# Gated attention with two heads in TensorE's row halves, and one ring of three PSUM banks for maxima and transposes

### What is the reference?

```python
logf = jax.nn.log_sigmoid(x @ Wf.T + bf)
c = jnp.cumsum(logf, axis=1).transpose(0, 2, 1)
scores = einsum('bihd,bjhd->bhij', q, k) * scale
scores = scores + c[:, :, :, None] - c[:, :, None, :]
scores = where(causal, scores, -inf)
p = softmax(scores)
attn = einsum('bhij,bjhd->bihd', p, v)
```

### What does the change do?

In segment B the operands have 64 rows per head instead of 86: 48 data, 10 constant, 3 gate, 3 maximum. Heads 0 and 1 of a group lie in partitions 0 to 63, heads 2 and 3 in 64 to 127, in the same slots. Consecutive pass-1 blocks alternate between the halves; pass 2 works on pairs (0, 2) and (1, 3). A causal mask, until now one product with the 128-row identity, becomes two products with 64 rows, of 128 and 64 columns. The transposes of outputs and maxima of all three attention segments lose bank 7 as their own, and it joins banks 0 and 1 in one ring of three for maxima and transposes. The masks are loaded as bf16 pieces.

```diff
+P1_RING = (0, 1, 7)
-                per = CHUNK // n if CHUNK // n != 3 else 2
-                for h0 in range(0, GH, per):
-                    PASS1.append((half, n, h0, per, t, t // 4 == half))
+            per_tile = GH * rows // P
+                    per = min(CHUNK // n, per_tile)
+                    for slot in range(0, per_tile, per):
+                        for side in range(P // rows):
+                            PASS1.append((half, n, side, slot, per, t, t // 4 == half))
-        p1_bank = lambda i: i % 6 if i < START else (i - START) % 2
+            p1_bank = lambda i: i % 6 if i < START else P1_RING[(i - START) % 3]
             def p1_before(i):
-            return max((j for j in range(max(0, i - 8), i) if p1_bank(j) == p1_bank(i)), default=-1) + 1
+                return max(i - 2, START) if i >= START else max(i - 5, 0)
+            pl.pairs = [(0, 1), (2, 3)] if rows == WHOLE else [(0, 2), (1, 3)]
...
-            gate_row = data + PAD
-            m_row = gate_row + 3 if gates else data
+            m_row = rows - 3 if gates else data
+            gate_row = m_row - 3
+            pad = gate_row - data
...
+                def ring_bank():
+                    i = n1[0]
+                    n1[0] += 1
+                    if p1_before(i):
+                        pe.wait_ge(p1_free, p1_before(i))
+                    return p1_bank(i)
...
                     for h in range(per):
-                        mm = pe.matmul(bank[:, h, :], aug_q[0:rows1, s, h0 + h, t * P:(t + 1) * P],
-                                       aug_k[0:rows1, s, h0 + h, half * CHUNK:half * CHUNK + n],
+                        mm = pe.matmul(bank[:, h, :], aug_q[r0:r0 + rows1, s, slot + h, t * P:(t + 1) * P],
+                                       aug_k[r0:r0 + rows1, s, slot + h, half * CHUNK:half * CHUNK + n],
                     if masked:
-                        mm = pe.matmul(bank[:, :, n - P:n], idb[:], mask_q.unsqueeze(1).to_broadcast([P, per, P]),
+                        for r in range(sides):
+                            later = masks[r0:r0 + rows, 1, r, r * rows:P]
+                            mm = pe.matmul(bank[:, :, n - P + r * rows:n], masks[r0:r0 + rows, 0, r, :],
+                                           later.unsqueeze(1).to_broadcast([rows, per, P - r * rows]),
...
-                        if j >= 4 * c:
-                            mm = pe.matmul(ps[:, bank, 0:P], idb[:], mask_k, start=False, stop=True)
+                    mm = scores(0)
+                    if sides == 1 and j >= 4 * c:
+                        mask(0, 0)
+                    mm = scores(1)
+                    if j >= 4 * c:
+                        for r in range(sides):
+                            for a in ((1,) if sides == 1 else (0, 1)):
+                                mm = mask(a, r)
...
                 def turn_out(g, c):
-                    if n_misc[0]:
-                        pe.wait_ge(misc_free, n_misc[0])
-                    n_misc[0] += 1
+                    bank = ring_bank()
...
+                for side in range(sides):
+                    r0, at = side * rows, h0 + side * per_tile
+                            if sides > 1:
+                                one = src(0)[part].rearrange("e h t -> e (h t)")
+                                sp.dma_start(flat(aug_q[r0 + r * d:r0 + (r + n) * d, s, :, :]),
+                                             one.unsqueeze(0).to_broadcast([n, d, per_tile * SEQ]))
...
-  attention_segment("attB", {"kind": "attn", "w": wA}, 8, wB, ffn=True, q_scale=8.0 ** -0.5, gates=True),
+  attention_segment("attB", {"kind": "attn", "w": wA}, 8, wB, ffn=True, q_scale=8.0 ** -0.5, gates=True, rows=HALF_ROWS),
```

More of the change, by code:

```diff
@@ L50 @@
 RUNS = [(0, 3), (3, 2), (5, 1)]
-PAD = 32
+WHOLE, HALF_ROWS = 128, 64
+P1_RING = (0, 1, 7)
 RING = 8192
@@ L139, in build @@
         idb = sb("idb", [P, P], BF16)
-        masks = sb("masks", [P, 2 * P], BF16)
-        mask_q = masks[:, 0:P]
-        mask_k = masks[:, P:2 * P]
+        masks_whole, masks_half = (sb(f"masks{rows}", [P, 3, P // rows, P], BF16) for rows in (WHOLE, HALF_ROWS))
         onesf = sb("onesf", [P, 2])
@@ L958, in build @@
[L958 to L991, removed]
-        p1_bank = lambda i: i % 6 if i < START else (i - START) % 2
-        def p1_before(i):
-            return max((j for j in range(max(0, i - 8), i) if p1_bank(j) == p1_bank(i)), default=-1) + 1
-        def attention(ph, name, d, w, before, ffn, scale=1.0, q_scale=None, rope=False, bias=False, gates=False):
+        class Plan:
+            pass
@@ new lines, in plan, with p1_before @@
+        def plan(rows):
+            per_tile = GH * rows // P
+            PASS1 = []
+            for half in range(2):
+                for t in range(4 * half, TILES):
+                    n = min(P * (t + 1) - CHUNK * half, CHUNK)
+                    per = min(CHUNK // n, per_tile)
+                    for slot in range(0, per_tile, per):
+                        for side in range(P // rows):
+                            PASS1.append((half, n, side, slot, per, t, t // 4 == half))
+            PASS2 = [(c, j) for c in range(CHUNKS) for j in range(4 * (c + 1))]
+            AHEAD, TURN_LAG = 0.17, 3
+            width = [(c + 1) * CHUNK - max(c * CHUNK, j * P) for c, j in PASS2]
+            ends = [(sum(width[:k]) + width[k] * (i + 1) / 4) / sum(width) for k in range(len(PASS2)) for i in range(4)]
+            DEAL = [[[] for _ in range(4)] for _ in PASS2]
+            EARLY = 0
+            for b in range(len(PASS1)):
+                due = (b + 1) / len(PASS1) - AHEAD
+                ahead = 1 if due > 0 else 2
+                EARLY += ahead == 2
+                at = min(i for i, e in enumerate(ends) if e > due + ahead - 1 - 1e-9)
+                DEAL[at // 4][at % 4].append((ahead, b))
+            last = max(i for i in range(4 * len(PASS2)) if (1, len(PASS1) - 1) in DEAL[i // 4][i % 4])
+            TURN_MAX = last + TURN_LAG
+            JOBS = [(a, dt, c) for dt in range(KD) for c in range(CHUNKS) for a in range(2)]
+            FIRST = len(JOBS) // KD
+            ORDER = [("qk", 0)]
+            for n in range(1, len(JOBS) + 1):
+                ORDER += [("qk", n)] if n < len(JOBS) else []
+                ORDER += [("rot", n - 1)]
+                if n >= 2 and n != FIRST + 1:
+                    ORDER.append(("rem2", n - 2))
+                ORDER.append(("rem1", n - 1))
+                if n == FIRST or n == len(JOBS):
+                    ORDER.append(("rem2", n - 1))
+                ORDER += {4: [("v", 0)], 5: [("v", 1), ("v", 2)], 6: [("v", 3)], 7: [("v", 4)], 8: [("v", 5)]}.get(n, [])
+            rest = [("v", 6), ("v", 7)]
+            for b in range(len(PASS1)):
+                ORDER.append(("max", b))
+                if b % 3 == 2 and rest:
+                    ORDER.append(rest.pop(0))
+            START = len(PASS1) + EARLY
+            p1_bank = lambda i: i % 6 if i < START else P1_RING[(i - START) % 3]
+            def p1_before(i):
+                return max(i - 2, START) if i >= START else max(i - 5, 0)
+            pl = Plan()
+            pl.rows, pl.per_tile, pl.masks = rows, per_tile, masks_whole if rows == WHOLE else masks_half
+            pl.PASS1, pl.PASS2, pl.DEAL, pl.EARLY, pl.TURN_MAX = PASS1, PASS2, DEAL, EARLY, TURN_MAX
+            pl.JOBS, pl.FIRST, pl.ORDER, pl.START, pl.p1_bank, pl.p1_before = JOBS, FIRST, ORDER, START, p1_bank, p1_before
+            pl.pairs = [(0, 1), (2, 3)] if rows == WHOLE else [(0, 2), (1, 3)]
+            return pl
@@ new lines, in attention @@
+        def attention(ph, name, d, w, before, ffn, scale=1.0, q_scale=None, rope=False, bias=False, gates=False, rows=WHOLE):
+            pl = plan(rows)
+            sides, per_tile, masks = P // rows, pl.per_tile, pl.masks
+            PASS1, PASS2, DEAL, EARLY, TURN_MAX = pl.PASS1, pl.PASS2, pl.DEAL, pl.EARLY, pl.TURN_MAX
+            JOBS, FIRST, ORDER, START, p1_bank, p1_before = pl.JOBS, pl.FIRST, pl.ORDER, pl.START, pl.p1_bank, pl.p1_before
+            used = SLOTS * per_tile * SEQ // 2
+            mparts = mparts_sb[:].rearrange("p (s r n) -> p s r n", s=sides, r=3)
+            aug_q, aug_k = (a[:, 0:used].bitcast(BF16).rearrange("p (s h t) -> p s h t", s=SLOTS, h=per_tile)
+                            for a in (arena_q, arena_k))
@@ L1017, in attention @@
             placed = [sem(f"placed{s}") for s in range(2)]
-            filled, p1_ready, p1_max, mp_ready, turned, misc_free, mT_ready = (
-                sem(s) for s in ("filled", "p1_ready", "p1_max", "mp_ready", "turned", "misc_free", "mT_ready"))
+            filled, p1_ready, p1_free, mp_ready, turned, mT_ready = (
+                sem(s) for s in ("filled", "p1_ready", "p1_free", "mp_ready", "turned", "mT_ready"))
             p2_ready, exp_done, pv_done, u_ready, normed, chain, clean = (
@@ L1045, in attention @@
             g_rem = g_log
-            last = 2 * SEQ * (SLOTS - 1)
```

(129 more changed lines are left out.)

34 lines of the change are left out of this document (13 added, 21 removed).

### What did one profiled run look like?

One profiled execution on the slowest core, in us unless ns is written; L12 is line 12 of the kernel. 1 busy time (PEld: TensorE's weight loads), 2 busy tenths in 40 slices (PEclk: granted clock), 3 DMA queues, 4 the chain that ended last, 5 costly groups with the idle time before them and its releaser, 6 DMA issues. The chain is left out here.

```text
span 2189.2 us, 31568 instructions
## 1 busy us (share of the span) xinstructions
PE 1881.5 (86%) x11664; PEld 1031.1 (47%) x11664; DVE 1467.1 (67%) x3002; ACT 1058.1 (48%) x1825; POOL 159.0 (7%) x137
## 2 busy tenths in 40 slices
PE   7677999789999897997776899978999988799777
PEld 5533437434444563436462343743444466343556
DVE  6768836478885457848766783547888545783876
ACT  5333563425666441565343256342566644256534
POOL 0310000000000000004131000000000000000413
PEclk9778999969999997998988799996999999699898
DMA  6037000331110116100013600043110012700001
GB/s 208 26 71 123 3 7 36 89 75 30 18 17 2 41 43 118 17 1 1 6 43 90 107 2 19 23 89 75 32 17 17 2 41 50 120 8 1 0 9 41
DMA packets 48994, 94.17 MB, mean 43 GB/s; under 512 B 9864, under 2 KB 42296, under 8 KB 43384
## 3 DMA queue, kind: packets, MB, share of 16 engines
q1 hardware_dynamic: 48832, 92.07, 19.5%
HBM read 67.70 MB, written 23.56 MB: 42 GB/s over the span
## 5 line engine op out<-in xcount | busy, mean ns | idle before, releaser
L1375 DVE TENSOR_REDUCE mx<-ps 128x1 f32<-128x512 f32 (+3 forms) x1216 | 749.8, 660 | 164.1 <-PE ps L1171 102.1
L1354 ACT ACTIVATE probs<-ps 128x1024 f32<-128x1024 f32 (+3 forms) x768 | 587.4, 810 | 348.6 <-PE ps L1190 247.4
L1167 PE MATMUL ps<-arena_k,arena_q 83*128 83x512 bf16 (+7 forms) x1536 | 477.0, 361 | 68.1 <-DMA arena_k<-parts_scratch 27.9
L1187 PE MATMUL ps<-arena_q,arena_k 99*128 99x512 bf16 (+7 forms) x1536 | 401.7, 331 | 14.9 <-ACT probs L1354 7.4
L1167 PEld LDWEIGHTS ps<-arena_k,arena_q 96*128 96x128 bf16 (+1 forms) x1536 | 140.9, 104 | 434.1 <-DVE mx L1375 312.7
L1206 PE MATMUL ps<-probs,v_aug 128*9 128x512 f32 (+7 forms) x3072 | 322.3, 492 | 0.0
L1187 PEld LDWEIGHTS ps<-arena_q,arena_k 99*128 99x128 bf16 (+1 forms) x1536 | 149.8, 99 | 143.4 <-ACT probs L1354 57.1
L1190 PE MATMUL ps<-masks,idb 128*128 128x128 bf16 x1024 | 202.8, 223 | 0.0
L1171 PE MATMUL ps<-masks,idb 128*128 128x128 bf16 (+2 forms) x704 | 190.4, 270 | 0.0
L672 ACT ACTIVATE sd<-var 128x1 f32<-128x1 f32 x144 | 29.2, 203 | 229.0 <-DVE var L625 229.0
L1405 DVE RECIPROCAL rec<-ps 128x16 f32<-128x16 f32 x64 | 16.1, 251 | 158.0 <-PE ps L1217 158.0
(11 more groups left out here) (179 smaller groups left out, 2933.8 us busy)
## 6 DMA issues: line engine op xcount, KB each, us to landing
parts_scratch<-attn_tok SPq DMA_DIRECT2D x36, 384.0 KB, 3.1
arena_q<-parts_scratch SPq DMA_DIRECT2D x96, 128.0 KB, 7.3
wL_lo<-wlo_scratch SPq DMA_DIRECT2D x4, 2144.0 KB, 7.8
arena_k<-parts_scratch SPq DMA_DIRECT2D x16, 384.0 KB, 6.8
arena_q<-parts_scratch SPq DMA_DIRECT2D x96, 64.0 KB
parts_scratch<-un SPq DMA_DIRECT2D x12, 384.0 KB, 3.0
arena_k<-parts_scratch SPq DMA_DIRECT2D x16, 256.0 KB, 8.6
arena_k<-parts_scratch SPq DMA_DIRECT2D x32, 128.0 KB, 9.7
```

The source lines that it names most:

```text
L1167: mm = pe.matmul(bank[:, h, :], aug_q[0:rows1, s, h0 + h, t * P:(t + 1) * P], aug_k[0:rows1, s, h0 + h, half * CHUNK:half * CHUNK + n], st ...
L1187: mm = pe.matmul(ps[:, bank, 0:N], aug_k[0:rows2, s, h, j * P:(j + 1) * P], aug_q[0:rows2, s, h, q0:q0 + N], start=True, stop=(j < 4 * c))
L1354: act.activation(probs[:, i % 4, :, 0:N], ps[:, b:b + 2, 0:N], ACT.Exp, scale=scale).then_inc(exp_done, 1)
L1375: dve.tensor_reduce(mx[:, g % 2, half, t, h0:h0 + per], ps[:, p1_bank(i), 0:per * n].rearrange("p (h n) -> p h n", h=per), AX, ALU.max).th ...
```

### How long did it take before?

| | |
|---|---|
| time, median of 3 | 2194.54 us |
| profiled execution: its own time, span | 2190.88 us, 2189.2 us |
| TensorE (PE) busy | 1881.5 us, 86% |
| VectorE (DVE) busy | 1467.1 us, 67% |
| ScalarE (ACT) busy | 1058.1 us, 48% |
| maxima of pass 1 (L1375, DVE), 1216 | 749.8 us |
| exponentials (L1354, ACT), 768 | 587.4 us |
| score products of pass 1 (L1167, PE), 1536 | 477.0 us |
| score products of pass 2 (L1187, PE), 1536 | 401.7 us |
| value products (L1206, PE), 3072 | 322.3 us |
| mask products (L1190, L1171, PE), 1728 | 202.8 + 190.4 us |

### Did it help?

Run time went down by 3.2%.

The changed kernel takes 2120.34 us (median of 4 runs, 2119.31 to 2125.34), the kernel before 2193.32 us; the ratio is 0.9677, with a 95% interval of 0.9661 to 0.9694. It is 73 us faster. The profiled execution took 2125.34 us with a span of 2123.7 us.

A forecast was written before the change was run, and what follows sets the result against it. TensorE was taken to bound the gated segment before, VectorE after. Savings of 56 us in 14 groups, 4 in the last groups and about 10 in the other segments make 70: 2194.5 - 70 = 2125 us, 2085 to 2168 in 8 of 10 cases.

The forecast's parts named there:

- the halves overlap: Score products of the gated segment: neighbours in different row halves might run side by side; if not, 2222 us; slower given 0.05.
- TensorE sets the pace before, VectorE after: Gated segment's loop: TensorE, busy 39.5 of 40 us, sets 32.0 us per group; after the change VectorE does, 28.0 us.
- up to 7.5: Gated segment: TensorE work per group, in us, that goes if neighbouring score products in different row halves overlap.
- The step that failed: Gated segment: overlap saves 4.0 us in each of 14 groups, 56 us; third bank counted only in the other segments.
- The 28.0 us per group: Gated segment's loop after the change: VectorE's work plus gaps gives a group 28.0 us, from 32.0.
- 26.3 + 0.3 us of work and 1.4 of gaps: VectorE per gated group: 26.3 us busy, about 0.3 for two split maxima, some 1.4 of gaps, an estimate.
- The 56 us: Gated segment: 4.0 us saved in each of 14 groups, seven per batch row, that still compute the next group's maxima.
- The third bank in the two other segments: Segments other than the gated one: a third bank removes part of the mutual waits, 0.8 us in 12 groups, about 10.
- The last groups of the gated segment: Gated segment's last groups, VectorE nearly idle and TensorE at 38.05 of 40 us: may give 2 us each, 4 together.
- The start of the gated segment: No saving was counted here; more and shorter loads were expected to be hidden by preceding work except at a segment's start.

### Why was the prediction right in the sum and wrong in its parts?

The forecast was 2125 us against 2120.3 measured: 70 us saved, measured 73. The main cause is that two things came together in the gated segment (B). Score products of two heads overlap in TensorE's row halves, and a third PSUM bank lets TensorE run one block of scores further ahead of the maxima that VectorE takes of them. Each alone does little there; both take a group of four heads from 31.98 to 28.07 us:

| group of B | two banks | three banks |
|---|---|---|
| one head over 83 to 86 rows | 31.98 us | 31.19 us |
| two heads in the halves | 31.84 us | 28.07 us |

In time: the third bank alone 2170.91 us, the halves alone 2183.33, both 2120.34, against 2193 before. 23 and 10 us add to 33, and 40 of the 73 come from the pair only; 36 of these are the twelve full periods of the gated segment.

- That the halves overlap was right. Two 512-column score products took 0.60 us and take 0.39. With the order changed so that neighbours share a half, and nothing else, a pair takes 0.60 us again and the kernel took 2153.92 us.
- "TensorE sets the pace before, VectorE after" was half right. Six microseconds less of VectorE's work per group gave only 0.9 us in the kernel before, where TensorE's products filled the time. In the changed kernel the same cut gave 1.9 us: VectorE, busy 89% of the loop, counts for more, but it does not set the pace alone. TensorE is still the busier of the two, 95%, and with the lighter maxima 97%. Its busy time per group fell from 31.5 to 26.6 us, by 4.9, where the forecast allowed up to 7.5.
- The step that failed is the one that drew 4.0 us per group, 56 in all, from the overlap of the halves, and counted the third bank only in the two other segments, for 10 us. With the halves and the old two banks a group took 31.84 us: both engines had slack, TensorE 11% and VectorE 20%, and waited for each other. Of 140 us of the loop TensorE waited 13.1 us for maxima, against 1.2 in the kernel before, so its saved time turned into waiting. While it works on the value products, 1.04 us, VectorE takes its maxima of what stands in the banks, 0.68 us each, and stands still until TensorE is back. With the third bank TensorE waits 2.1 us for maxima, and VectorE's idle time per group halves, from 6.3 to 3.1 us. The same three banks also serve the transposes of outputs and maxima; what that part does was not tried by itself.
- The 28.0 us per group met the measured 28.07 by two errors that cancel. VectorE was put at 26.3 + 0.3 us of work and 1.4 of gaps; it has 25.0 of work and 3.1 of idle time. Part of the lower work is that a full maximum adds 628 ns of busy time instead of 649, with fewer breaks between them. The 26.3 was also read from one window of 40 us; 140 us of the loop give 25.9.
- The 56 us were also 4.0 us times 14 groups. Only 12 periods, six in each batch row, are full ones: they gave 47 us. The overcount was made good by the start of the segment, in the last point of this list, which is luck.
- The third bank in the two other segments was put at 0.8 us per group and 10 us in all. The group measured 0.79, but of the three periods counted in each of those segments only two are full: 1.8 us for each of four, 7 us.
- The last groups of the gated segment were put at 2 us each; the stretch over the last one fell by 2.4.
- The start of the gated segment was left at no gain and gave 4 to 5 us per batch row. It was 2.6 to 3.2 us shorter with the halves and two banks and 0.5 to 1.4 with the third bank alone, so it belongs mostly to the halves. Lighter maxima shorten the same stretch by about 7 us with or without the change; what the halves save in it was not taken apart.

### What carries over to other kernels?

When two engines hand blocks over through a few buffers, less work on the busier one can turn into waiting, as it did here with two banks and 1.04 us of value products between the blocks. Look at the busy shares and at what each engine waits for: if no engine is near its limit (here 125, 112 and 86 of 140 us), look at the hand-over. Products in different row halves paid only where they stood next to each other in the queue, and here each change between a 64-row and a 128-row form cost about 0.10 us, so give what stands between them the same form, masks too. Test such a pair of changes as a two-by-two table: neither single run here would have shown what both do.

### What did the runs show of the hardware?

Score products in rows 0 to 63 and 64 to 127 run side by side when they stand next to each other in the queue: a pair of 512 columns takes 0.39 us, one alone 0.38, and a pair in the same half 0.60. The Trainium skill, TensorE: Matmul & The Clock Gate, Part 3, says that products in different tiles of the array run concurrently, and this trace agrees for two row halves.

Not expected: with four heads in the same half and masks over all 128 rows, products of the two forms started 0.16 us apart against 0.06 where both were in the 128-row form, and the granted clock fell to 0.50 in a window in which TensorE counted as busy for all of its 40 us. That kernel took 2623.39 us. A busy share of 100% in the profile is no sign of a full clock.
